# Causal mask of layer 1's maxima: all packs on VectorE, one instruction per head

## What was changed

The first eight maxima packs of layer 1 (one head each) are already masked on VectorE: one instruction adds `mask_strip` to the scores and reduces by maximum. The three packs with two and four heads are masked by a product of an identity and a causal tile that TensorE adds into the bank, and VectorE reduces the whole pack in one instruction. After the change these three packs too are added and reduced on VectorE, with one instruction per head (2 + 2 + 4 per unit), and layer 1 has no mask products. Layer 0 keeps its own.

```diff
@@ pe_max_pack
             for g in range(g0, g0 + heads):
                 last = nc.tensor.matmul(bk[:, (g - g0) * w:(g - g0 + 1) * w], q_of(u)[0:MROW, g, qt * P:(qt + 1) * P],
                                         k_of(u)[0:MROW, 0:w], start=True, stop=True)
-            if l == 1 and heads == 1:
+            if l == 1:
                 last.then_inc(s_mp[k], 1)
                 return
@@ dve_maxima
-            if l == 1 and heads == 1:
-                scores = MX[n % 2][:, 0:w]
-                nc.vector.tensor_tensor_reduce(scores, scores, mask_strip[:, T - w:T], 1.0, -BIG, ALU.add, ALU.max,
-                                               nmax[:, u % 2, g0, qt:qt + 1]).then_inc(s_mr[k], 1)
+            if l == 1:
+                for g in range(heads):
+                    scores = MX[n % 2][:, g * w:(g + 1) * w]
+                    last = nc.vector.tensor_tensor_reduce(scores, scores, mask_strip[:, T - w:T], 1.0, -BIG, ALU.add,
+                                                          ALU.max, nmax[:, u % 2, g0 + g, qt:qt + 1])
+                last.then_inc(s_mr[k], 1)
                 return
```

## The program it belongs to

```python
def _diff_attn(query, Wq, Wk, Wv, Wo, lq1, lk1, lq2, lk2, g):
    ...
    q = q * scaling
    attn = jnp.einsum('bhtd,bhsd->bhts', q, k)
    attn = jnp.nan_to_num(attn)
    causal = jnp.triu(jnp.full((T, S), -jnp.inf, attn.dtype), k=1)
    attn = jax.nn.softmax(attn + causal, axis=-1)
    ...
    attn = attn[:, :, 0] - lam * attn[:, :, 1]
    out = jnp.einsum('bhts,bhsd->bhtd', attn, v)
    rms = jax.lax.rsqrt(jnp.mean(out * out, axis=-1, keepdims=True) + 1e-05)
    ...
```

## Baseline

| | |
|---|---|
| median of three runs | 2177.72 us |
| profiled execution, its own time | 2183.14 us |
| its span in the trace | 2181.4 us |
| PE busy | 1994.8 us (91%) |
| DVE busy | 1410.1 us (65%) |
| ACT busy | 884.2 us (41%) |
| POOL busy | 683.3 us (31%) |
| mean granted TensorE clock | 0.97 of full speed |
| chain that ended last | PE 73%, DVE 10%, DMA 4%, ACT 4%, issue 3% |

### Profiler output for the unedited kernel

The page is one execution under the profiler, slowest core; times in us unless marked ns, Lnnn a source line. Parts: engine busy times, 40 slices in busy tenths (PEclk is TensorE's granted clock), DMA queues, the critical chain, the costliest instruction groups (busy, mean ns, idle before and its releaser), DMA issues.

```text
span 2181.4 us, 33324 instructions
## 1 busy us (share of the span) xinstructions
PE 1994.8 (91%) x11874; PEld 1429.7 (66%) x11874; DVE 1410.1 (65%) x3219; ACT 884.2 (41%) x1749; POOL 683.3 (31%) x846
## 2 busy tenths in 40 slices
PE   3299999999999999999999999999999999999998
PEld 2157667586666767676675766757666676767766
DVE  5475775757755676657757577565775667655773
ACT  2243452525524254333624346252552425433352
POOL 3332441414313232233413234141441323322331
PEclk7589999999999999999999999999999999999999
DMA  7722524244231533116331262423423253311630
GB/s 259 273 58 97 181 60 112 69 137 144 71 95 59 179 117 103 43 55 204 102 99 54 83 191 72 112 68 129 139 73 96 70 175 112 95 56 59 193 98 15
DMA packets 105381, 240.48 MB, mean 110 GB/s; under 512 B 16824, under 2 KB 27064, under 8 KB 104960
## 3 DMA queue, kind: packets, MB, share of 16 engines
q1 hardware_dynamic: 85200, 173.44, 26.4%
q0 software_dynamic: 14256, 43.94, 6.7%
q10 hardware_dynamic: 5760, 20.97, 2.9%
HBM read 179.67 MB, written 57.82 MB: 109 GB/s over the span
## 4 chain that ended last, share of the span: by engine, by line
PE 73%; DVE 10%; DMA 4%; ACT 4%; issue 3%; POOL 0%; ACTq 0%; DVEq 0%; SPq 0%
PE bank L433 22%; PE bank L595 14%; PE bank L516 11%; PE bank L482 9%; PE bank L532 8%; DVE nmax L773 4%; DMA qring<-mneg 3%; PE bank L614 3%; PE bank L489 2%; DVE bank L770 1%; PE bank L542 1%; ACT probs L673 1%; ACT shared L643 1%; PE bank L495 1%; DVE probs L788 1%
## 5 line engine op out<-in xcount | busy, mean ns | idle before, releaser
L433 PE MATMUL bank<-xnT,upring 128*128 128x512 f32 (+1 forms) x2208 | 705.3, 405 | 1.3 <-DVE hbuf L810 1.3
L673 ACT ACTIVATE probs<-bank 128x512 f32<-128x512 f32 (+1 forms) x752 | 406.5, 557 | 338.2 <-PE bank L516 313.0
L773 DVE TENSOR_REDUCE nmax<-bank 128x2 f32<-128x512 f32 (+3 forms) x544 | 354.2, 658 | 205.7 <-PE bank L489 191.6
L433 PEld LDWEIGHTS bank<-xnT,upring 128*128 128x128 f32 x2208 | 404.9, 192 | 57.7 <-DVE hbuf L810 9.8
L516 PE MATMUL bank<-qring,kring 128*128 128x512 f32 (+1 forms) x880 | 367.6, 422 | 60.5 <-ACT probs L673 24.5
L482 PE MATMUL bank<-kring,qring 127*128 127x128 f32 (+3 forms) x1280 | 375.3, 347 | 22.1 <-DMA kring<-k_img 12.0
L770 DVE CUSTOM_DVE_ANT_0 bank<-bank,mask_strip 128x512 f32<-128x512 f32 (+1 forms) x512 | 320.0, 635 | 108.8 <-PE bank L482 107.7
L595 PE MATMUL bank<-wdown,hbuf 128*128 128x256 f32 x1408 | 327.5, 382 | 0.0
L482 PEld LDWEIGHTS bank<-kring,qring 127*128 127x128 f32 x1280 | 230.3, 194 | 94.2 <-DVE nmax L770 18.2
L595 PEld LDWEIGHTS bank<-wdown,hbuf 128*128 128x128 f32 x1408 | 260.2, 191 | 32.7 <-issue 1.7
L516 PEld LDWEIGHTS bank<-qring,kring 128*128 128x128 f32 x880 | 170.1, 195 | 159.1 <-ACT probs L673 59.7
(11 more groups left out here) (133 smaller groups left out, 2093.5 us busy)
## 6 DMA issues: line engine op xcount, KB each, us to landing
upring<-up_img SPq DMA_DIRECT2D x136, 512.0 KB, 3.9
upring<-up_img ACTq DMA_DIRECT2D x40, 512.0 KB, 5.4
q_img<-probs SPq DMA_DIRECT2D x32, 512.0 KB, 3.8
kring<-k_img SPq DMA_DIRECT2D x64, 256.0 KB, 3.1
qring<-q_img SPq DMA_DIRECT2D x32, 384.0 KB, 5.0
qring<-q_img SPq DMA_DIRECT2D x192, 64.0 KB, 2.0
up_img<-hbuf POOLq DMA_DIRECT2D x22, 512.0 KB, 4.2
q_img<-probs SPq DMA_DIRECT2D x32, 256.0 KB, 4.9
```

Source lines behind the costliest of these rows:

```text
L433: last = nc.tensor.matmul(out_ap, part_a(a, pa, k), part_b(b, pb, k), start=(n == 0), stop=(n == len(steps) - 1))
L673: nc.scalar.activation(pr, pr if biased else scores, ACT.Exp, scale=scale).then_inc(s_exp, 1)
L773: nc.vector.tensor_reduce(nmax[:, u % 2, g0:g0 + heads, qt], MX[n % 2][:, 0:heads * w].rearrange("p (g n) -> p g n", g=heads), AX.X, ALU.m ...
```

## Measured

New time over old: 1.0087, so slower.

The changed kernel took 2199.26 us (median of four runs, 2197.39 to 2201.44) where the kernel before took 2180.16 us (median of four, 2177.53 to 2183.87). The ratio is 1.0087, 95% interval 1.0065 to 1.0108: slower, by 19 us.

What follows compares the result with a forecast made beforehand. VectorE's finish before the turn was taken to set each layer 1 unit's length: 0.6 us later in 56 units, +34 us, plus 3 us for the eight passes ahead, giving 2214 us, range 2203 to 2226.

Steps and rivals of the forecast that it cites:

- What bounds a pass: At layer 1's turn TensorE waits for VectorE, whose finish sets each unit's length; TensorE's saved 0.51 us becomes waiting.
- The length of the eight instructions: VectorE's masked per-head instructions in layer 1: four at 437 ns, four at 305 ns, 2.97 us against about 2.1 before.
- The loss per pass: Turn in layer 1's units comes 0.6 us later, in 56 units: +34 us.
- the handovers and gaps: Before layer 1's turn: 0.1 to 0.2 us for handovers, 0.05 us for gaps between VectorE's instructions.
- VectorE without a gap: From the end of the first two-head pack's products, VectorE runs all eight masked instructions without a gap.
- The passes ahead of layer 1's first unit: Eight maxima passes before layer 1's first unit, with products to cover the wait: another +3 us.
- The way to the other side: Narrow instructions cost less, VectorE no later; TensorE's 0.51 us counts in 64 passes: -33 us, 2145 us; faster: 0.06.

## Looking back

### Why the prediction was wrong in size and right in direction

The main cause of the outcome is the splitting of three packs into eight per-head instructions on VectorE, at a place where TensorE can only wait for it. With one masked instruction per pack in place of one per head, all else the same, the kernel ran at 0.9955 (0.9940 to 0.9970) of the time before; with one per head at 1.0087 (1.0065 to 1.0108). The splitting costs 1.3%, 29 us; without it the change would have gained 10 us. Two of the three packs carry the cost. VectorE took 0.11 us longer over the first two-head pack, whose bank TensorE needs for the last pack, and 0.34 us longer over the last pack, which the turn waits for: 0.46 us in each pass. The kernel was predicted at 2214 us (2203 to 2226) and took 2199.26 us.

- **What bounds a pass: right.** The prediction said that each pass of maxima in layer 1 ends with a transpose (the turn) that waits for VectorE, and that the time TensorE saves would turn into waiting there. TensorE's idle time at the turn that ends with VectorE rose from 66.4 to 117.6 us. Both sums count product and weight load apart and take in layer 0, so the 66.4 us, of which 32.8 are layer 0's, say less than the prediction read from them; the idle time ahead of the product alone rose from 16.1 to 42.1 us.
- **The length of the eight instructions: the step that failed.** The prediction drew a line through the durations of the wider masked instructions, to 437 and 305 ns at 256 and 128 columns, and laid eight of these end to end: 2.97 us. The instructions do last 457 and 323 ns, but each starts 0.08 us before the one before it ends, so they are 0.38 and 0.25 us apart. All eight took 2.74 us, a wait of 0.13 us among them, and the handovers 0.07 us. The turn came 2.81 us after the first two-head pack's products and not 3.15 to 3.2; before the change it was 2.60. The loss per pass is thus 0.2 us (0.22 as the mean of 56 passes) and not 0.6, 12 us and not 34. Of the 0.39 us between 3.20 and 2.81, 0.23 us are this term and the rest are the handovers and gaps, which were put at 0.23 and took 0.07 us.
- **VectorE without a gap: wrong, by 0.13 us.** It was said to run through all eight instructions. It stood still for 0.13 us ahead of the last four, because the last pack's products came 0.72 us after VectorE had released their bank. Without that wait the eight would have taken 2.61 us, so this miss hid about a third of the overestimate.
- **How a spacing could have been read.** In the kernel before, masked instructions of 512 columns started 0.70 us apart, which looks like their duration; that was TensorE's pace, as score product, maxima product and up-projection product took 0.23 us each. The accumulator read, which started 0.62 us after its instruction, showed when VectorE was free. The Trainium skill, "Vector Engine (DVE) Microarchitecture Reference", section "Measured stream behaviour on trn2", gives 1.0417 ns per column and about 75 ns per instruction after overlap. By these figures I estimate 1.0417 x 128 + 75 = 208 ns at 128 columns and 342 ns at 256. For plain reductions the traces agree: they started 0.20 and 0.34 us apart. The masked instruction was 0.04 us above that estimate (0.25 us at 128 columns, 0.38 at 256). The Trainium skill's page "VectorE: DVE Perf Modes", section "Two Vector instructions with no wait between them", says that an instruction which also writes its accumulator is two instructions, and the trace has both.
- **The passes ahead of layer 1's first unit: right in size.** Forecast +3 us, measured 8 x 0.35 = 2.8 us. No sum stood behind the forecast, so this is luck as much as insight.
- **The way to the other side.** The prediction priced the saving on TensorE, should the turn not wait longer, at 0.51 us x 64 = 33 us. With the mask products gone and VectorE's whole-pack reductions kept, the turn came only 0.37 us earlier and the kernel gained only 14 us. The second of the three mask products, 0.13 us, had run while TensorE would have waited for a bank in any case, and VectorE's three reductions then stood back to back. Even without VectorE's extra work the change had less to win than the mask products' rows sum to.
- **Which pack carries the loss.** The four-head pack, last before the turn. Changed alone it made the kernel 1.0060 (1.0045 to 1.0075) times as long and the turn 0.18 us later. The two-head packs alone cost 1.0022 (1.0008 to 1.0035) and 0.05 us: of their 0.26 us of mask products only the first 0.13 us counted, and the last pack's products need the bank that two narrow instructions hold 0.18 us longer.
- **Splitting or masking.** Plain reductions per head, with no mask at all, ran at 0.9990 (0.9979 to 1.0001) where whole-pack reductions ran at 0.9938 (0.9916 to 0.9961): splitting alone is about 0.5%, 11 us. The remaining 1.0% up to the changed kernel is the masked kind, split: VectorE's time went from 0.76 to 0.87 us on the first two-head pack and from 0.88 to 1.10 us on the last, 0.33 us in a pass. Not split, the masked kind cost 0.2% (0.9955 against 0.9938).

What stays open: the passes and the kernels' times do not match one to one. Without mask products the passes of layer 1 shortened by 22.5 us in all and the kernel by 14. In the profiled executions the stretches from one turn to the next pass's first 256-column product summed to 511.7 us before, to 517.3 us with the shortest passes (2.63 us; one of its stretches, at a mean granted clock of 0.85, was 1.8 us longer than its like) and to 505.1 us with the longest (3.58 us). In these stretches TensorE's waits for the transfer of the row of maxima were 21.2, 22.1 and 14.5 us, which is a part of it; the rest is not explained. Whether a third bank for the packs would free the saving of the two-head packs was not tried.

### What to carry to other kernels

Price a VectorE instruction by the spacing from start to start where the engine waits for nothing, not by its duration and not by a spacing that another engine paces; then a split into n pieces costs (n - 1) fixed parts, here 0.06 to 0.07 us for a plain reduction and 0.12 us for one that reads its accumulator. Before work is moved from the busiest engine to a less busy one, look at who is waited for at the next hand-over: VectorE was busy 65% of the time here and was still the one that TensorE waited for. Where two buffers alternate, a longer reader delays the next writer, so follow the path through the buffers: a saving on a pack that nobody waits for, as on the second two-head pack here, is worth nothing.

### What the hardware showed that was not expected

- A masked add-and-maximum instruction has a fixed part of about 0.12 us in its spacing (0.38 us at 256 columns and 0.25 us at 128, so 0.13 us per 128 columns and 0.12 us beside), a plain maximum reduction about 0.07 us (0.34 us at 256 columns and 0.20 us at 128).
- A product that is taken out gives nothing back where a later one waits for a buffer. From the start of the second two-head pack's products to what follows the last pack's products it took 1.01 us before (511.00 to 512.01) and 0.97 us without the mask product of 0.13 us that lay in it (508.68 to 509.65).
- In the 56 passes inside a unit of layer 1 the time from VectorE's release of a bank to the end of the four 128-column products in it was 0.72 to 0.73 us in the kernels before and after and in all six variants, 0.05 us of it until the first weight load started.
